# VectorE's order around x, G, the maxima and the sums, and four transposes of x ahead of the last folds, in a fused cross-attention kernel

## The edit

Two of the four tiles of x, those that ScalarE normalises, are transposed for qc 0 and 1 ahead of the folds of the last block (four transposes); the other twelve transposes stay where the sixteen were. The copy of x's reciprocal deviations moves from PSUM bank 4 to bank 7. On VectorE dot_v goes behind the normalising of x, bias_g(0) ahead of dot_t(0), dot_t(1) behind the maxima of entry 0, dot_c2(0) ahead of the low half of W2's first block, and invert(1) ahead of the low halves of C for entry 0.

```diff
-X_RSTD_PLACE = (4, 480)
+X_RSTD_PLACE = (7, 480)
+EARLY_TURNS = 2
@@
-            def turn_x(qc):
-                if qc == 0:
+            def turn_x(qc, tiles):
+                if 0 in tiles:
                     pe.wait_ge(x_normed_act, NT)
+                if TILES - 1 in tiles:
                     pe.wait_ge(x_normed_dve, TILES - NT)
                     pe.wait_ge(k_sum_ready, EC)
-                for t in range(TILES):
+                for t in tiles:
                     last = nc.tensor.transpose(ps[:, XT_BANK0 + qc, t * NR:(t + 1) * NR], x[0:NR, t, qc * P:(qc + 1) * P],
                                                ident[0:NR, 0:NR])
-                last.then_inc(xt_filled, 1)
+                if TILES - 1 in tiles:
+                    last.then_inc(xt_filled, 1)
@@
+            for qc in range(EARLY_TURNS):
+                turn_x(qc, range(NT))
             fold_a(EC - 1, 0)
             fold_a(EC - 1, 1)
             for qc in range(QC):
-                turn_x(qc)
+                turn_x(qc, range(NT if qc < EARLY_TURNS else 0, TILES))
             fold_a(EC - 1, 2)
             fold_a(EC - 1, 3)
@@ VectorE
             dot_ck(3)
-            dot_v()
             place_x_rstd()
             for t in range(NT, TILES):
                 normalise_x(t)
+            dot_v()
             lo_a(0)
@@
             take_ca()
+            bias_g(0)
             dot_t(0)
-            bias_g(0)
-            dot_t(1)
             lo_g(0)
@@
             for j in range(MT):
                 max_p(0, j)
+            dot_t(1)
             bias_p(0)
@@
             bias_p(1)
+            dot_c2(0)
             lo_w2(0)
@@
             for k in range(KC):
                 scale_c(0, k)
-            dot_c2(0)
+            invert(1)
             for k in range(KC):
                 lo_c(0, k)
-            invert(1)
             dot_c2(1)
```

## The program it belongs to

```python
def reference(x, ctx, Wq, bq, Wk, bk, Wv, bv, Wd, bd, g_q, be_q, g_kv, be_kv):
    # x (16, 224, 512), ctx (16, 750, 384), Wq (512, 512), Wk and Wv (512, 384), Wd (512, 512), float32
    qn, kvn = layer_norm(x, g_q, be_q), layer_norm(ctx, g_kv, be_kv)
    q = einsum('bnq,eq->bne', qn, Wq) + bq
    k = einsum('bmk,ek->bme', kvn, Wk) + bk
    v = einsum('bmk,ek->bme', kvn, Wv) + bv
    attn = softmax(einsum('bne,bme->bnm', q, k), axis=-1)
    hidden = einsum('bne,fe->bnf', einsum('bnm,bme->bne', attn, v), Wd) + bd
    return x + hidden
```

## Baseline

| | |
|---|---|
| time, median of 3 runs (lowest to highest) | 80.21 us (79.77 to 80.31) |
| profiled execution, its own time | 80.33 us |
| its span on the slowest core, core 0 (all: 76.3 to 78.5) | 78.5 us |
| busy: TensorE, VectorE, ScalarE, GpSimd | 90%, 72%, 54%, 57% |
| chain that ended last: PE, DVE, ACT, issue | 60%, 19%, 10%, 5% |
| mean granted TensorE clock, core 0 | 0.992 |

### One profiled run, no edit

The page is one execution under the profiler, slowest core; times in us unless marked ns, Lnnn a source line. Parts: engine busy times, 40 slices in busy tenths (PEclk is TensorE's granted clock), DMA queues, the critical chain, the costliest instruction groups (busy, mean ns, idle before and its releaser), DMA issues.

```text
span 78.5 us, 1345 instructions; the slowest of 8 cores (76.3 to 78.5 us)
## 1 busy us (share of the span) xinstructions
PE 70.8 (90%) x455; PEld 60.3 (77%) x455; DVE 56.4 (72%) x159; ACT 42.6 (54%) x73; POOL 44.6 (57%) x57
## 2 busy tenths in 40 slices
PE   2876999998999999999999999999999999999700
PEld 2654555554879997999999878689999998999600
DVE  0042549999688999798747989746889799997400
ACT  6002113672999605899983999995894161600000
POOL 4023164699798999869999999999900000000000
PEclk9999999999999999999999999999999999999996
DMA  0879989999999869999996000000000000006134
GB/s 6 201 132 274 307 294 348 308 320 335 306 323 309 313 162 385 270 299 308 335 242 152 15 4 0 0 0 0 0 0 8 0 0 0 0 4 186 49 115 126
DMA packets 4367, 12.64 MB, mean 161 GB/s; under 512 B 493, under 2 KB 1671, under 8 KB 3975
## 3 DMA queue, kind: packets, MB, share of 16 engines
q1 hardware_dynamic: 4359, 12.54, 52.7%
HBM read 11.62 MB, written 0.92 MB: 160 GB/s over the span
## 4 chain that ended last, share of the span: by engine, by line
PE 60%; DVE 19%; ACT 10%; issue 5%; POOL 1%; DVEq 0%; POOLq 0%
PE ps L323 16%; PE ps L299 8%; PE ps L300 8%; PE ps L301 8%; PE ps L457 4%; PE ps L458 4%; PE ps L459 4%; DVE z_stats L756 4%; ACT xt_hi L543 3%; DVE top L771 3%; PE ps L476 3%; ACT rt_hi L551 2%; DVE p_sum L804 1%; DVE a_lo L665 1%; PE ps L312 1%
## 5 line engine op out<-in xcount | busy, mean ns | idle before, releaser
L323 PE MATMUL ps<-wkc,wkq 128*128 128x385 f32 x32 | 13.7, 593 | 1.0 <-ACT wkc L533 1.0
L323 PEld LDWEIGHTS ps<-wkc,wkq 128*128 128x128 f32 x32 | 7.3, 235 | 6.7 <-issue 2.7
L1000 POOL TENSOR_TENSOR z_lo<-z,z_hi 125x384 fp32r<-125x384 f32 x12 | 11.8, 1066 | 0.0
L995 POOL TENSOR_TENSOR rt_lo<-raw_t,rt_hi 128x750 fp32r<-128x750 f32 x6 | 10.8, 1809 | 0.9 <-ACT rt_hi L551 0.9
L457 PE MATMUL ps<-pt_hi,z_hi 125*128 125x224 f32 x36 | 10.2, 284 | 0.0
L299 PE MATMUL ps<-g_hi,rt_hi 128*125 128x224 f32 x36 | 10.0, 279 | 0.1
L458 PE MATMUL ps<-pt_lo,z_hi 125*128 125x224 f32 x36 | 9.9, 275 | 0.0
L459 PE MATMUL ps<-pt_hi,z_lo 125*128 125x224 f32 x36 | 9.8, 273 | 0.0
L300 PE MATMUL ps<-g_lo,rt_hi 128*125 128x224 f32 x36 | 9.8, 272 | 0.0
L301 PE MATMUL ps<-g_hi,rt_lo 128*125 128x224 f32 x36 | 9.8, 272 | 0.0
L1006 POOL TENSOR_TENSOR wvd_lo<-wvd,wvd_hi 128x512 fp32r<-128x512 f32 (+1 forms) x8 | 9.0, 1169 | 1.0 <-ACT wvd_hi L570 1.0
(11 more groups left out here) (113 smaller groups left out, 184.6 us busy)
## 6 DMA issues: line engine op xcount, KB each, us to landing
z<-in_ctx SPq DMA_DIRECT2D x2, 1152.0 KB, 17.4
raw_t<-in_ctx_cols SPq DMA_DIRECT2D x6, 375.0 KB, 13.6
wvd<-in_wvd SPq DMA_DIRECT2D x4, 448.0 KB, 6.9
wkq<-in_wkq SPq DMA_DIRECT2D x3, 448.0 KB, 9.2
x<-in_x SPq DMA_DIRECT2D x2, 512.0 KB, 9.4
wd_rows<-in_wd_rows SPq DMA_DIRECT2D x1, 1024.0 KB, 12.5
x_cols<-in_x_cols SPq DMA_DIRECT2D x1, 896.0 KB, 10.1
out<-x_cols SPq DMA_DIRECT2D x8, 112.0 KB, 1.9
```

Of the source, the lines that this page charges most:

```text
L323: last = nc.tensor.matmul(into, wkq[:, e, at:at + P], wkc[:, e, 0:KD + 1], start=start, stop=stop)
L995: nc.gpsimd.tensor_tensor(rt_lo[b][:, k, :], raw_t[b][:, k, :], rt_hi[b][:, k, :].bitcast(F32), ALU.subtract).then_inc(rt_split, 1)
L1000: nc.gpsimd.tensor_tensor(z_lo[b][0:MK, j, :], z[b][0:MK, j, :], z_hi[b][0:MK, j, :].bitcast(F32), ALU.subtract).then_inc(z_split[b], 1)
```

## On the chip

Slower: a run takes 5.6% more time than it did.

The changed kernel takes 84.68 us (median of 4 runs, 83.94 to 85.80) against 80.06 us before (79.77 to 80.31). The ratio is 1.0565, 95% interval 1.047 to 1.066: 5.6% slower, where 79.2 us was forecast. In the profiled execution (83.94 us) the cores of one die took 1% longer than those of the other, but all five executions of this kernel show the same pattern, a lowered clock on most single cores of both dies.

What follows compares the result with a forecast made beforehand. TensorE, busy for 90% of the span, was taken to bound the kernel; gains at three waits summed to 0.75 us on core 0 and up to 1.6 us on core 2, taken as 1.0 us: 79.2 us, from 78.6 to 79.9 us.

Steps and rivals of the forecast that it cites:

- VectorE's late normalising held the transposes of x, and early transposes fit TensorE's wait: Turning of x and last block's folds: waits of 0.81 and 0.78 us on core 2; gain about 1.2 us, core 0 0.3.
- one dot fewer ahead of G's low half lets the scores start at once: Start of the scores: one dot (0.74 us) moved behind the maxima, first score no longer held, about 0.25 us gained.
- the inversion of the sums, no longer behind a dot, frees TensorE by 0.2 us at the end of the contexts: End of the contexts: the dot for c, ahead of the inversion, held TensorE for 0.2 us.
- all this gives 1.0 us: Three places together: 0.75 us on core 0, up to 1.6 us on core 2, 1.0 us taken for the slowest core.
- the dot for c is 0.74 us and fits where VectorE idled 1.2 us for the high half of W2: Dot for c, 0.74 us, moves from ahead of the inversion to VectorE's 1.2 us idle wait for W2's high half.
- The way to slower that was named: Dots ahead of maximum's bias and W2's low half lengthen VectorE's chain: 1.5 less 0.5 us, 81.2 us; slower by over 1%: 0.04.

## Looking back

### Why the prediction was wrong

The main cause of the slowdown is one moved instruction: the dot for c of the first output block, a VectorE operation with both inputs in SBUF, was put where GpSimd works without a pause on subtractions that read SBUF too. It took 5.22 us in place of 0.74 us on core 0, and 4.69 to 5.39 us on seven of eight cores. With that line alone put back the kernel took 78.23 us, against 79.59 us for the kernel before on the same chip; the whole change took 84.68 us (80.06 us before it), and that line alone moved, in the kernel before, 85.04 us. That it is a matter of the two engines meeting is shown from both sides: with the dot's second input taken from PSUM (a wrong value, at the same size) it took 0.75 us at the same place (77.83 us in all), and with GpSimd held for it, both inputs in SBUF, it took 0.75 us as well (78.02 us).

How the loss comes to its size. From the transposing of the second maxima to VectorE's last addition to the output the changed kernel took 50.03 to 79.31 us on core 0, 29.28 us, and with the dot put back 50.66 to 73.33 us, 22.67 us. Set side by side matmul by matmul, the difference of 6.6 us has three parts. TensorE ran out of work at the second entry's contexts for 2.88 us, as the low halves of the exponentials came late, and was 3.02 us behind when it went on. Short waits in the next 2 us, and the first matmuls at the lower clock, added 0.54 us. Then its granted clock, which had been 1.00, was 0.50, that is 1.2 GHz: from 62 to 68 us 34 matmuls started in place of 63, and by 68.78 us TensorE had lost another 3.05 us. The cores of the same execution bear the split out: core 1, whose dot took 1.51 us, had no hole and took 75.9 us; core 6 had a hole of 2.35 us, kept its full clock and took 78.3 us; core 5 had one of 3.04 us, ran about half as long at the half clock as the others and took 80.3 us; the other five, with holes of 2.61 to 3.02 us and the half clock for longer, took 81.8 to 82.2 us.

Point by point:

- **That VectorE's late normalising held the transposes of x, and early transposes fit TensorE's wait**: right. On core 2 TensorE's wait of 0.81 us ahead of the transposes is gone, and four transposes stand at 17.30 us ahead of the last block's folds, where it had waited 0.78 us.
- **That one dot fewer ahead of G's low half lets the scores start at once**: right. The first score follows the last product by 0.21 us, the pace of the products, in place of 0.45 us.
- **That the inversion of the sums, no longer behind a dot, frees TensorE by 0.2 us at the end of the contexts**: right. On core 0 it goes on 0.11 us after the start of the last matmul of the contexts in place of 0.33 us.
- **That all this gives 1.0 us**: right in kind, somewhat small. With the dot for c put back the gain was 79.59 − 78.23 = 1.4 us (0.8 to 2.0% of the time), and with the whole change in place and GpSimd held for the dot 79.59 − 78.02 = 1.6 us (1.2 to 2.2%). Which term of the sum was too small no run parts out.
- **That the dot for c is 0.74 us and fits where VectorE idled 1.2 us for the high half of W2**: this is the step that failed. It took 5.22 us there on core 0, and TensorE waited for what stood behind it. The idle time was there, but the 0.74 us was measured at 63.78 us, when GpSimd had done; the new place lies at 51.3 us, inside a row of twelve subtractions that lasts to 55.9 us after the change, and to 56.9 us before it. A duration was carried from one place to another without looking at what GpSimd did there.
- **The way to slower that was named** (both dots landing on VectorE's chain, 81.2 us) had the right engine and too small a price: it counted the dots at their undisturbed length and left out the clock. The other dot, the one for t behind the maxima, kept its 0.74 us and did no harm.

The warning stood in the profile before. The dot for v, of 128x4 elements, took 0.90 us there on core 0, more than the dot of 128x512 at 63.78 us, and ended within 0.02 us of GpSimd's addition, which ran from 16.45 to 17.45 us. The prediction priced the gain of moving it by that number and did not ask why it was so large. Moved, it took 0.15 to 0.21 us on seven cores, where it began before GpSimd's next addition or within 0.02 us of its start, and 0.87 us on core 5, where it began 0.15 us after that start and again ended 0.02 us after the addition did (17.79 to 18.79 us).

The Trainium skill, "SBUF — State Buffer", section "Who interferes with whom", states this meeting: a VectorE instruction with two SBUF inputs contends with a GpSimd instruction that reads SBUF, and the one that comes second is blocked. The trace agrees: 4.69 to 5.39 us on seven cores beside GpSimd's subtractions, 0.75 us with one input in PSUM.

### What to carry to other kernels

Before an instruction of VectorE is moved, look at where its inputs lie and what GpSimd does at the new place: with both inputs in SBUF its length beside an idle GpSimd says nothing of its length beside a busy one: 0.74 us here, and 5.22 us. A small operation that is far longer than a large one of its kind may be a wait in disguise, and what ended together with it may tell on what. And where TensorE runs with little slack, a stall ahead of it may cost twice, once for the hole and once for the clock behind it; here, on core 0, the one was 3.0 us and the other about as much.

### What the runs showed of the hardware

The dot did not wait for the one subtraction under way but for the whole row: on core 0 it began in the profile at 51.27 us and ended at 56.49 us, while subtractions went on at a pace of 0.97 us to 55.94 us. On all seven cores with a long dot, it ended 0.54 to 0.56 us after the last subtraction. The Trainium skill, "SBUF — State Buffer", section "Summary: rules for kernel authors", describes the second to issue as blocked until the first has finished. The trace differs, and it decides here: four further subtractions, started after the dot (on core 0 from 52.04 to 54.94 us), went ahead of it.

On core 1 the dot did get in between two: it ended 0.55 us after the subtraction that it had met, took 1.51 us in all, and the next subtraction took 1.46 us in place of 1.01 us. Why that core differed no run shows. It was not the moment of issue alone: the dot of core 1 began 0.05 us after the start of a subtraction, that of core 5 0.04 us after one, and took 5.39 us. Nor does it look tied to the core: in three other executions of this kernel, of which only the spans are known, another core (7, 4 and 6) took 75.3 to 76.3 us at a clock of 0.998 to 1.000, as core 1 did here.

A hole of 2.35 us on core 6 left TensorE's clock at 1.00, and one of 2.61 us on core 4 was followed by 0.50. With the dot moved alone, holes of 2.55 to 2.79 us on all eight cores were followed by 0.50. What sets these apart was not tried.
